# The six middle attention units written out instead of looped, on all five engines

## The diff under test

In the five places where an engine loops over the middle units, the hardware loop becomes a Python loop, so that the instructions of all six units are emitted one after the other. The unit's number is then a constant everywhere: each wait compares with a constant, and the two helper increments, which are emitted only where the number is not a constant, are not emitted. Two conditions on the kind of the number become conditions on its value, so that the same two waits stay.

```diff
@@ load of a unit's q and k, SyncE
-                        if not isinstance(n, int):
+                        if n >= 1:
                             sp.wait_ge(valued, n * NSTEP)
                         load_unit(k + 1 if i else k, 1 - i)
 
             unit(0, 0, 0, PLAN_FIRST, True)
-            with sp.Fori(0, UNITS // 2 - 1) as k:
+            for k in range(UNITS // 2 - 1):
                 unit(2 * k + 1, k, 1, PLAN, True)
                 unit(2 * k + 2, k + 1, 0, PLAN, True)
@@ GpSimd
-            with pool.Fori(0, UNITS // 2 - 1) as k:
+            for k in range(UNITS // 2 - 1):
                 unit(2 * k + 1, PLAN)
                 unit(2 * k + 2, PLAN)
@@ TensorE
-            with pe.Fori(0, UNITS // 2 - 1) as k:
+            for k in range(UNITS // 2 - 1):
                 unit(2 * k + 1, k, 1, PLAN, False)
                 unit(2 * k + 2, k + 1, 0, PLAN, False)
@@ ScalarE
-            with act.Fori(0, UNITS // 2 - 1) as k:
+            for k in range(UNITS // 2 - 1):
                 unit(2 * k + 1, k, 1, PLAN, PLAN, True)
                 unit(2 * k + 2, k + 1, 0, PLAN, PLAN, True)
@@ VectorE
-            with dve.Fori(0, UNITS // 2 - 1) as k:
+            for k in range(UNITS // 2 - 1):
                 unit(2 * k + 1, k, 1, PLAN)
                 unit(2 * k + 2, k + 1, 0, PLAN)
```

## The computation

```
xn = layernorm(x)
q, k, v = lora(xn, Wq, Aq, Bq), lora(xn, Wk, ...), lora(xn, Wv, ...)   # 2 x 16 x 2048 x 16
s = einsum('bhqd,bhkd->bhqk', q, k) / sqrt(16) + slopes * (i - j) + causal mask
p = softmax(s)
o = einsum('bhqk,bhkd->bhqd', p, v)
x = x + o @ Wp.T + fp4_ffn(xn)
```

## Baseline

| what | value |
|---|---|
| median of 3 runs | 1313.08 us |
| the profiled execution, its own time | 1312.84 us |
| its span in the trace | 1311.1 us |
| TensorE matmul (PE) busy | 1259.0 us, 96% |
| VectorE (DVE) busy | 1094.5 us, 83% |
| ScalarE (ACT) busy | 808.2 us, 62% |
| GpSimd (POOL) busy | 304.6 us, 23% |
| instructions | 26471 |
| chain that ended last | PE 85%, DVE 8%, issue 2%, ACT 2%, POOL 1% |

### Its profile

The page is one execution under the profiler, slowest core; times in us unless marked ns, Lnnn a source line. Parts: engine busy times, 40 slices in busy tenths (PEclk is TensorE's granted clock), DMA queues, the critical chain, the costliest instruction groups (busy, mean ns, idle before and its releaser), DMA issues.

```text
span 1311.1 us, 26471 instructions
## 1 busy us (share of the span) xinstructions
PE 1259.0 (96%) x7524; PEld 619.0 (47%) x7524; DVE 1094.5 (83%) x2677; ACT 808.2 (62%) x1761; POOL 304.6 (23%) x440
## 2 busy tenths in 40 slices
PE   6799999999999999999999999999999999999998
PEld 4577777777776333333333333333333333333237
DVE  7979998888897899888888788888878889889403
ACT  2454455444453677776776676777767677677782
POOL 4634434344432110111101111021010111111112
PEclk9999999999999999999999999999999999999999
DMA  7022221311111250160080052034008008000003
GB/s 228 13 48 55 61 50 37 61 37 29 33 37 38 37 66 2 19 83 2 2 101 3 3 73 30 2 45 57 3 4 100 3 2 98 5 2 2 1 1 128
DMA packets 74489, 52.40 MB, mean 40 GB/s; under 512 B 54399, under 2 KB 68503, under 8 KB 74351
## 3 DMA queue, kind: packets, MB, share of 16 engines
q1 hardware_dynamic: 74350, 50.69, 22.8%
HBM read 33.51 MB, written 16.78 MB: 38 GB/s over the span
## 4 chain that ended last, share of the span: by engine, by line
PE 85%; DVE 8%; issue 2%; ACT 2%; POOL 1%; DMA 0%; SPq 0%; DVEq 0%; POOLq 0%; ACTq 0%
PE bank L905 20%; PE bank L854 19%; PE bank L883 17%; PE bank L731 10%; PE bank L763 6%; PE bank L724 4%; PE bank L978 2%; PE bank L716 2%; PE bank L757 1%; PE bank L871 1%; PE bank L786 1%; DVE bank L1304 1%; ACT arena L1125 1%; PE bank L862 1%; DVE chunk_max L1299 1%
## 5 line engine op out<-in xcount | busy, mean ns | idle before, releaser
L1299 DVE TENSOR_REDUCE chunk_max<-bank 128x1 f32<-128x512 f32 x768 | 500.8, 684 | 57.2 <-PE bank L854 55.6
L1125 ACT ACTIVATE arena<-bank 128x512 f32<-128x512 f32 (+1 forms) x640 | 318.0, 581 | 139.4 <-PE bank L883 139.3
L854 PE MATMUL bank<-arena 99*128 99x512 bf16 (+3 forms) x1204 | 344.7, 353 | 1.6 <-DVE chunk_max L1299 0.4
L883 PE MATMUL bank<-arena 102*128 102x512 bf16 (+3 forms) x1280 | 336.9, 349 | 6.8 <-issue 5.8
L1304 DVE CUSTOM_DVE_ANT_0 bank<-bank,mask_row 128x128 f32<-128x128 f32 (+3 forms) x512 | 248.5, 496 | 37.8 <-PE bank L854 37.3
L854 PEld LDWEIGHTS bank<-arena 99*128 99x128 bf16 x1204 | 96.7, 97 | 322.8 <-DVE chunk_max L1299 160.8
L883 PEld LDWEIGHTS bank<-arena 102*128 102x128 bf16 x1280 | 119.4, 98 | 109.4 <-ACT arena L1125 13.7
L1125 ACT ACTIVATE w_rest<-bank 128x512 f32<-128x512 f32 (+1 forms) x320 | 127.2, 473 | 63.8 <-PE bank L883 63.1
L905 PE MATMUL bank<-arena 128*32 128x512 f32 (+1 forms) x1280 | 164.4, 586 | 1.0 <-ACT o_t L1135 0.6
L731 PE MATMUL bank<-w_gate_up,arena 128*128 128x512 f32 (+1 forms) x512 | 162.0, 460 | 0.0
L1125 ACT ACTIVATE w_gate_up<-bank 128x512 f32<-128x512 f32 (+1 forms) x320 | 139.6, 536 | 34.7 <-PE bank L883 34.2
(11 more groups left out here) (127 smaller groups left out, 1382.6 us busy)
## 6 DMA issues: line engine op xcount, KB each, us to landing
arena<-qk_scratch SPq DMA_DIRECT2D x84, 256.0 KB
qk_scratch<-arena SPq DMA_DIRECT2D x96, 128.0 KB, 2.2
out_dram<-x_all SPq DMA_DIRECT2D x8, 512.0 KB, 2.9
arena<-qk_scratch SPq DMA_DIRECT2D x48, 64.0 KB, 3.1
x_all<-in_L_attn_x_dram SPq DMA_DIRECT2D x1, 2304.0 KB, 14.3
x_all<-in_L_attn_x_dram SPq DMA_DIRECT2D x1, 1536.0 KB, 10.2
arena<-neg_rows SPq DMA_DIRECT2D x96, 4.0 KB
arena<-alibi_dram SPq DMA_DIRECT2D x8, 96.0 KB
```

What stands on the lines that cost most here:

```text
L854: nc.tensor.matmul(ring_ps[slot][:, 0:keys], q_t[i][0:ROWS_MAX, h, t * P:(t + 1) * P], k_t[i][0:ROWS_MAX, h, c * GROUP:c * GROUP + keys], ...
L883: last = nc.tensor.matmul(score_ps[h][:, off:GROUP], k_t[i][0:ROWS_EXP, h, kb * P:(kb + 1) * P], q_t[i][0:ROWS_EXP, h, g * GROUP + off:(g ...
L1125: nc.scalar.activation(probs[step % PROB_BUFFERS][:, h, off:GROUP], score_ps[h][:, off:GROUP], ACT.Exp).then_inc(exped, 1)
L1299: V.tensor_reduce(dst, scores[:, 0:keys], AX.X, ALU.max).then_inc(taken, 1)
```

## On the chip

Faster: a run takes 1.6% less time than it did.

The changed kernel takes 1292.26 us (median of four runs, 1291.44 to 1294.78) against 1312.66 us (1311.93 to 1313.72). The ratio is 0.9841, with a 95% interval of 0.9828 to 0.9855: 20.4 us are gone, where 10 were forecast.

The account below looks back on a forecast made before the run. The prediction took TensorE to bound the attention, busy for 103.9 of 105.4 us between neighbouring units. Its terms gave 1313.1 - 8.7 - 0.8 - 0.6 = 1303.0 us, with a range from 1299 to 1307 us.

Parts of the forecast that it names:

- The jumps: Two jumps back, unit 2 to 3 and 4 to 5: each costs 4.3 us on the path, so 8.7 us go.
- The increments: VectorE's 64 helper increments per unit, 8 us in all: 13 us of slack per unit, so a tenth counted, 0.8 us.
- a matter of the plan's order: TensorE's wait for the mask, 1.0 us in each of six units: follows the plan, which stays; none counted.
- The register waits: Register arithmetic of the waits in the six middle units: 0.1 us counted for each, 0.6 us in all.
- The way to a slower kernel: Fetching code used once stalls each of six units like a jump: 17 us more, 1330 us; chance of slower 0.03.

## Looking back

### Why the prediction was wrong: the sizes of the increments and the register waits

The direction was right, but the time fell by 20.4 us and not by 10. The main cause of the measured outcome is twofold. The jumps back of the loops went (8.7 us), and so did the helper increments on VectorE and GpSimd (1.37 us in each of six units, 8.2 us). VectorE's waits against a register were another 2.7 us. The prediction had sized only the jumps rightly.

- **The jumps, 8.7 us: right.** The windows across a jump fell from 109.73 and 109.78 us to the length of all others; beyond what every window lost this is 8.7 us. The reason given, that all engines jump at the same place, is not needed for this size: TensorE's own jump nearly makes it up. With TensorE's loop alone put back the two windows with a jump were 2.6 and 4.4 us longer than the others. With VectorE's alone it was 1.8 each, with those of ScalarE and SyncE 1.1, with GpSimd's nothing. These don't add up, since the jumps overlap: all five together cost 4.3, of which TensorE is idle for 2.8 to 3.0 us, and most of the rest goes to its clock, which fell behind both jumps. The instruction queues point at the fetch of code. With TensorE's loop put back they moved 1.15 and 0.36 MB against 0.97 and 0.36 written out; with VectorE's 0.97 and 0.48, with those of ScalarE and SyncE 0.97 and 0.44. With GpSimd's, whose jump is free, they moved no more than written out. The Trainium skill says in "Runtime: NRT & Kernel Launch", section Instruction fetch mechanics, that a taken branch whose target is outside what is held has to fetch it first, and stalls. By that rule the trace agrees: TensorE was idle for 2.67 us across its first jump when its loop alone was put back, with no producer late. That the fetch is the whole cost of the jump is not shown, as no run parts it from other costs of a branch.
- **The increments, forecast 0.8 us: the step that failed, 8.2 us measured.** The prediction said that VectorE has 13 us of slack in each unit, and so counted a tenth of its increments' time. With VectorE's 64 increments alone put back, a unit took 104.48 us and not 103.51: 0.97 us of their 1.3 us were on the path. The slack is an average over the unit. VectorE and TensorE hand three banks to and fro, and where masked maxima (those of score tiles on the diagonal, each with an increment ahead) stand close together TensorE waits for a bank and then VectorE for its filling. With the increments back TensorE's weight loads waited 9.1 us longer for masked maxima over the six units, and VectorE 8.0 us longer for TensorE. So what lengthens VectorE's turn there lengthens the whole, though VectorE shows idle time. That TensorE is busy for 103.9 of 105.4 us did not make this time its own either: its busy time fell to 102.4 us for the same instructions. The prediction left out GpSimd's 32 increments per unit altogether. These cost another 0.40 us per unit, through the mask that TensorE waits for; by the trace only the four within one split, just ahead of that mask, are on the path. The prediction called that wait a matter of the plan's order; it fell from 1.0 to 0.6 us with the same plan.
- **The register waits, forecast 0.6 us: too small, about 2.7 us.** On VectorE they cost 0.45 us per unit: with its loop put back, increments and all, a unit takes 104.93 us, and with the increments alone 104.48. On GpSimd (103.93 us with the loop, 0.42 more than without, all but 0.02 of it explained by the increments), on ScalarE and SyncE (103.52) they cost nothing. On TensorE the unit was even 0.12 us shorter with them. The parts sum to 1.7 us per unit, the change brought 1.9; the remaining 0.2 us was not traced.
- **The ground for the small register term was a comparison that could not carry it.** The prediction took two windows that are partly written out, of 105.39 and 105.28 us beside 105.41 looped, as a sign that writing out brings at most 0.15 us for a unit. (A window goes from one unit's second copy of its sums, `o_t`, to the next unit's; there are four such copies in a unit.) But the first of them holds the last two thirds of unit 0, which has another plan with 164 scores for maxima where a middle unit has 160. (Those are the 160 items named for a unit ahead; with its transposes it has 168.) Its stretch from the second to the fourth copy of `o_t` was 75.8 us before and 75.7 after, while a middle unit's was 75.7 before and 74.0 after. The equality before was two differences that cancelled. The second window holds the looped two thirds of unit 6 and only the first third of unit 7. It did compare the same work in both forms, but only in that third, with 11 of a unit's 64 masked maxima: looped it takes a middle unit 29.69 us, and written out 29.52. The other 1.73 of the 1.90 us are lost in the part that both windows could not compare.
- **The way to a slower kernel, code used once that has to be fetched: it did not happen.** The six middle windows are 103.51 or 103.52 us long, with no stall in any. The instruction queues moved less than before (0.97 and 0.36 MB against 1.15 and 0.56). Per executed instruction that is 62 bytes, and 65 in the looped kernel, so looping had saved no fetching.

The last unit, the same code in both kernels, was 1.5 us shorter from its second to its third copy of `o_t`. TensorE's clock made the difference: in both kernels TensorE waits 1.7 us for GpSimd's split there, and only in the kernel before did the clock fall behind it. With TensorE's loop put back the fall was there again, and in the five other experiments it was not. So it stood in both kernels in which TensorE loops and in none of the six in which it does not, one trace each; whether the loop brings it about was not tested.

### What to carry to other kernels

An engine's slack is to be read in the stretch where the extra instruction stands, and not from a unit's sum: where two engines hand a few banks to and fro, time added to either one's turn is time of the whole, though both show idle time. To learn what looping costs, compare the same items in both forms; where none exist, the comparison has to be said to be open, and the range widened by it. When a loop on several engines is written out, TensorE's jump and the instructions that stand between a wait and its operation are what is worth removing; register arithmetic has to be priced engine by engine, as here it cost 0.45 us per unit on VectorE and nothing on TensorE, with some 2,000 more instructions there.

### What the runs showed of the hardware

**An increment costs by where it stands.** A semaphore increment of 17 ns on GpSimd, put between a wait and its operation, delayed the operation by about 0.1 us where the engine was waiting. One of 21 ns on VectorE cost 15 ns of the whole (0.97 us over 64).

**Waits against a register, with the arithmetic that goes with them, cost VectorE time at a dependency.** The next two fences show the read of the accumulator and the negation that waits for it, first in the kernel before and then with VectorE's increments but constants in its waits:

```profile
598.07 0.14 DVE L1304 DVE_READ_ACCUMULATOR2_ANT chunk_max<- 128x1 f32 x1
598.36 0.22 DVE L1318 TENSOR_REDUCE neg_max<-chunk_max 128x16 f32<-128x64 f32 x1
```

```profile
599.34 0.14 DVE L1304 DVE_READ_ACCUMULATOR2_ANT chunk_max<- 128x1 f32 x1
599.52 0.22 DVE L1318 TENSOR_REDUCE neg_max<-chunk_max 128x16 f32<-128x64 f32 x1
```

From start to start it is 0.29 us against 0.18. A unit has four such negations, and 4 x 0.11 us is as large as the 0.45 us that VectorE's loop costs a unit beyond the increments; that all four lie on the path is not shown.

**A jump back costs microseconds, and part of it is the clock.** Around the first jump of the kernel before (the last but two column is the granted clock as a share of 2.4 GHz):

```profile
747.00:750.00 3.00, 3.00 (x27) 0.97 (x24) 3.00 (x9) 0.85 (x5) 0.64 (x1) 1.00 0.01 3
750.00:753.00 3.00, 0.18 (x4) 0.00 (x0) 0.43 (x1) 2.00 (x4) 0.64 (x1) 1.00 0.04 11
753.00:756.00 3.00, 2.98 (x20) 1.48 (x21) 2.20 (x5) 2.26 (x6) 0.48 (x1) 0.75 0.03 8
756.00:759.00 3.00, 3.00 (x15) 0.75 (x14) 1.54 (x5) 1.58 (x5) 0.16 (x1) 0.68 0.00 0
```

TensorE is idle for 2.84 us and then runs at a mean of 0.75 and 0.68, partly at 1.2 GHz, for some 6 us. In the run with TensorE's loop alone, its first jump (2.67 us idle) was followed by a clock of 1.00 and cost 2.6 us. Its second (3.04 us idle) had a window of mean clock 0.98 and cost 4.4 us. Of the 1.8 us more, 0.4 are the longer idle time, so by an estimate from these rows the fall cost 1.4 us. An idle time of 1.68 us in the last unit was followed by the fall in the kernel before, which made that stretch 1.5 us longer, and by none after the change:

```profile
1230.90:1234.00 3.10, 3.09 (x17) 0.72 (x18) 0.41 (x1) 2.06 (x4) 0.21 (x1) 0.74 0.01 3
```

```profile
1212.40:1215.50 3.10, 3.04 (x20) 0.98 (x20) 0.41 (x1) 2.29 (x5) 0.16 (x2) 1.00 0.01 3
```

The Trainium skill, "Advanced Engine Details and Errata", section Control Flow Timing, puts an unconditional branch at about 51 ns and a compare-and-branch at about 108 ns. The jumps measured here cost 1.1 to 4.4 us of the whole except on GpSimd, so for a loop body of this size the measurement decides.
